# Seven-product sums moved to VectorE, |w| loads reordered, seven w2 tiles made ternary in FFN1

## The diff under test

The last sums of the output blocks leave GpSimd: VectorE now does eight additions per quad (six before), each with one operand read from PSUM, and GpSimd keeps the five weight sums. More |w| tiles are summed before FFN1 (74 full tiles instead of 68), the remaining 108 halves are spread over 36 quads instead of 120 over 56, and each quad's halves are issued before its w1 block. The w2 threshold is made at quad 38 instead of 58; both thresholds are begun earlier than they are finished. Seven w2 tiles instead of three are made ternary ahead of FFN2, all in FFN1, in quads 40 to 58, through a staging slot of their own; the load of the first 12 blocks of `hd` moves from quad 32 to behind them.

```diff
 W_KV0 = 6
-NW_KV = 22
+NW_KV = 26
 NW_Q = 32
-NW_WO = 14
+NW_WO = 16
...
-THR2_QUAD = 58
+THR2_QUAD = 38
...
-THR1_ITEM = 34
+THR1_ITEM = 30
 W1_PRE = 4
 PRE_ITEM = [48, 52, 56, 60]
-W2_PRE = 3
+PRE2_QUAD = [40, 43, 46, 49, 52, 55, 58]
+W2_PRE = 7
...
         if s == 0 and g == 0 and q < W2_PRE:
-            return mb8[:, (10 + 2 * q) * KB:(12 + 2 * q) * KB]
+            o = 2 * q * KB if q < 4 else (2 + 2 * q) * KB
+            return mb8[:, o:o + 2 * KB]
         return r38[:, q * 2048:(q + 1) * 2048]
...
+    w2_slot7 = r1f[:, 12288:14336]
+
+    def w2_stage(r):
+        if r < W2_PRE:
+            return w2_slot7
+        j = (r - W2_PRE) % 3
+        return maf[:, j * 2048:(j + 1) * 2048] if j < 2 else mcf[:, 0:2048]
+
+    def w2_signal(r):
+        return d_s7 if r < W2_PRE else (d_st[0], d_st[1], d_mc)[(r - W2_PRE) % 3]
+
     def w2_load_no(r):
-        return 16 * (N_ST[r % 3] + (32 if r % 3 < 2 else 0) + r // 3 + 1)
+        if r < W2_PRE:
+            return 16 * (r + 1)
+        j = (r - W2_PRE) % 3
+        return 16 * ((N_ST[j] + 32 if j < 2 else 0) + (r - W2_PRE) // 3 + 1)
...
+        def load_w2(r):
+            if r == 0:
+                e.wait_ge(d_x1[2], 16 * 5)
+            elif r < W2_PRE or r >= W2_PRE + 3:
+                e.wait_ge(v_w2, r if r < W2_PRE else r - 2)
+            elif r < W2_PRE + 2:
+                e.wait_ge(v_w1, 63 + r - W2_PRE)
+            else:
+                e.wait_ge(t_m, n_m(63, M3))
+                e.wait_ge(p_q, n_qs(31, Q2))
+            e.dma_start(out=w2_stage(r), in_=w2h[r // 16, r % 16]).then_inc(w2_signal(r), 16)
+
         for u in range(NU):
-            if 5 + u < NFC and u >= 1:
-                load_w1(4 + u)
             for h in w_behind_u(u - 1) if u >= 1 else ():
                 if h + 3 < NW_HALF:
                     load_half(h + 3)
-            if u == 32:
-                load_hid(0, 0, 0, 12, d_ha[0])
+            if u + 2 in PRE2_QUAD:
+                load_w2(PRE2_QUAD.index(u + 2))
+            if 5 + u < NFC and u >= 1:
+                load_w1(4 + u)
         load_w1(NFC - 1)
-
-        def load_w2(r):
-            if r < 2:
-                e.wait_ge(v_w1, 63 + r)
-            elif r == 2:
-                e.wait_ge(a_abs, NW_ALL)
-            else:
-                e.wait_ge(v_w2, r - 2)
-            e.dma_start(out=stage(r % 3), in_=w2h[r // 16, r % 16]).then_inc(d_st[r % 3], 16)
-
-        for r in range(3):
-            load_w2(r)
+        load_w2(W2_PRE)
+        load_w2(W2_PRE + 1)
+        e.wait_ge(v_w2, W2_PRE)
+        load_hid(0, 0, 0, 12, d_ha[0])
         e.wait_ge(t_m, n_m(62, M3))
         load_hid(0, 0, 12, 36, d_ha[1])
-        load_w2(3)
         e.wait_ge(t_m, n_m(63, M3))
+        load_w2(W2_PRE + 2)
         load_hid(0, 0, 36, 60, d_ha[2])
-        load_w2(4)
         e.wait_ge(d_hs[2], n_hs(31))
         e.wait_ge(d_hs[3], n_hs(31))
         load_hid(0, 0, 60, 64, d_ha[3])
-        e.wait_ge(v_q, n_q(63, VC12))
-        e.wait_ge(p_c, n_pc(63))
+        e.wait_ge(v_q, n_q(63, VC22))
         e.wait_ge(a_h, n_h(63, H22))
         e.wait_ge(d_hs[1], n_hs(31))
         for i in range(4):
-            load_w2(5 + i)
+            load_w2(W2_PRE + 3 + i)
             load_hid(0, 1, 16 * i, 16 * i + 16, d_hb[i])
-        for r in range(9, 64):
+        for r in range(W2_PRE + 7, 64):
             load_w2(r)
...
-        def last_sums(u):
-            e.wait_ge(v_q, n_q(u, VC12))
-            e.tensor_tensor(tq(u, 3), tq(u, 3), tq(u, 2), ALU.add).then_inc(p_c)
-            e.wait_ge(p_c, n_pc(u) - 1)
-            e.tensor_tensor(tq(u, 3), tq(u, 3), tq(u, 1), ALU.subtract).then_inc(p_c)
...
-                e.wait_ge(v_q, n_q(u - 2, VC12))
+                e.wait_ge(v_q, n_q(u - 2, VC22))
             product(u, M1, w_sum(j, 1), xsum(P, 0))
 
             if u < NU_CL + 2:
                 e.wait_ge(v_bs, 4 + 2 * P + 2)
             if not first:
                 e.wait_ge(a_c, n_c(u - 1, C1))
+                e.wait_ge(v_q, n_q(u - 1, VF2))
             product(u, M4, w_half_block(2 * j + 1, 1), xblk(P, 1, 0))
 
             if not first:
...
                 e.wait_ge(p_bs, P + 1)
             if not first:
                 e.wait_ge(a_c, n_c(u - 1, C5))
+                e.wait_ge(v_q, n_q(u - 1, VF1))
             product(u, M6, w_sum(j, 2), xsum(P, 1))
...
-            if i == THR1_ITEM - 1:
-                make_threshold(0)
+            if i == THR1_ITEM - 2:
+                begin_threshold(0)
+            if i == THR1_ITEM + 1:
+                finish_threshold(0)
...
-        def sum_c12(u):
+        def sum_m3(u):
             e.wait_ge(t_m, n_m(u, M3))
             e.tensor_tensor(tq(u, 2), PB[m_bank(u, M3)], tq(u, 2), ALU.add).then_inc(v_q)
+            e.wait_ge(v_q, n_q(u, VH2))
+            e.tensor_tensor(tq(u, 0), PB[m_bank(u, M3)], tq(u, 0), ALU.add).then_inc(v_q)
 
         for u in range(NU_CL, NU):
             j, P = u // 2, u % 2
             if u > NU_CL:
-                sum_c12(u - 1)
+                sum_m3(u - 1)
             if u == THR2_QUAD:
-                make_threshold(1)
+                finish_threshold(1)
             if j + 1 < 32:
                 tern_w1(2 * (j + 1) + P)
-            elif u == NU - 1:
-                tern_w2(0, 0)
 
             e.wait_ge(a_c, n_c(u, C5))
             if u >= NU_CL + 2:
                 e.wait_ge(a_h, n_h(u - 2, H22))
-            e.tensor_tensor(tq(u, 3), tq(u, 1), tq(u, 2), ALU.subtract).then_inc(v_q)
-            e.wait_ge(v_q, n_q(u, VD))
-            e.tensor_tensor(tq(u, 0), tq(u, 0), tq(u, 3), ALU.add).then_inc(v_q)
+            e.tensor_tensor(tq(u, 3), tq(u, 1), PB[m_bank(u, M5)], ALU.subtract).then_inc(v_q)
+            e.wait_ge(v_q, n_q(u, VF1))
+            e.tensor_tensor(tq(u, 3), PB[m_bank(u, M1)], tq(u, 3), ALU.add).then_inc(v_q)
             e.wait_ge(t_m, n_m(u, M6))
-            e.wait_ge(v_q, n_q(u, VG))
-            e.tensor_tensor(tq(u, 3), PB[m_bank(u, M6)], tq(u, 0), ALU.add).then_inc(v_q)
+            e.tensor_tensor(tq(u, 0), PB[m_bank(u, M6)], tq(u, 0), ALU.add).then_inc(v_q)
             e.wait_ge(t_m, n_m(u, M7))
-            e.wait_ge(v_q, n_q(u, VH))
-            e.tensor_tensor(tq(u, 0), PB[m_bank(u, M7)], tq(u, 0), ALU.add).then_inc(v_q)
+            e.wait_ge(v_q, n_q(u, VF2))
+            e.tensor_tensor(tq(u, 3), PB[m_bank(u, M7)], tq(u, 3), ALU.add).then_inc(v_q)
             e.wait_ge(t_m, n_m(u, M2))
             e.tensor_tensor(tq(u, 1), PB[m_bank(u, M2)], tq(u, 1), ALU.add).then_inc(v_q)
-        sum_c12(NU - 1)
-        for q in range(1, W2_PRE):
-            tern_w2(0, q)
+            e.wait_ge(v_q, n_q(u, VH1))
+            e.tensor_tensor(tq(u, 0), tq(u, 0), PB[m_bank(u, M2)], ALU.subtract).then_inc(v_q)
+            if u == THR2_QUAD - 1:
+                begin_threshold(1)
+            if u in PRE2_QUAD:
+                tern_w2(0, PRE2_QUAD.index(u))
+        sum_m3(NU - 1)
...
         def copy_product(u, i, k, slot):
             e.wait_ge(t_m, n_m(u, i))
-            if u >= NU_CL + 2 and k != C1:
-                e.wait_ge(p_c, n_pc(u - 2))
             if u >= NU_CL + 2:
                 e.wait_ge(a_h, n_h(u - 2, H22))
             e.activation(tq(u, slot), PB[m_bank(u, i)], AF.Copy).then_inc(a_c)
...
             copy_product(u, M4, C4, 1)
             copy_product(u, M5, C5, 2)
             if u > NU_CL:
-                e.wait_ge(p_c, n_pc(u - 1))
-                gelu(u - 1, 1, 1, tq(u - 1, 3))
+                e.wait_ge(v_q, n_q(u - 1, VC22))
+                gelu(u - 1, 1, 1, tq(u - 1, 0))
             for h in halves[1:]:
                 abs_half(h)
             if u > NU_CL:
                 store_hid(u - 1, 1)
             e.wait_ge(v_q, n_q(u, VF))
-            gelu(u, 0, 0, tq(u, 0))
+            gelu(u, 0, 0, tq(u, 3))
             e.wait_ge(v_q, n_q(u, VC21))
             gelu(u, 0, 1, tq(u, 1))
```

More of the change, by code:

```diff
@@ L301, in build_nc @@
     d_h = sems("d_h", 3)
+    d_s7, d_mc = sem("d_s7"), sem("d_mc")
     d_wq = sems("d_wq", 3)
@@ L321, in build_nc @@
                          "a_c", "a_ls2", "a_rs2")]
-    p_id, p_b2, p_bs, p_q, p_c = [sem(n) for n in ("p_id", "p_b2", "p_bs", "p_q", "p_c")]
+    p_id, p_b2, p_bs, p_q = [sem(n) for n in ("p_id", "p_b2", "p_bs", "p_q")]
     M1, M4, M5, M6, M7, M2, M3 = range(1, 8)
@@ L333, in n_c @@
         return 3 * (u - NU_CL) + i
-    VD, VG, VH, VF, VC21, VC12 = range(1, 7)
+    VF1, VF2, VH1, VF, VC21, VH2, VC12, VC22 = range(1, 9)
     def n_q(u, i):
-        return 6 * (u - NU_CL) + i
+        return 8 * (u - NU_CL) + i
     HF, H21, H12, H22 = range(1, 5)
@@ L351, in n_qs @@
         return 5 * (j - NU_CL // 2) + i
-    def n_pc(u):
-        return 2 * (u - NU_CL) + 2
     def m_bank(u, i):
@@ L365, in build_nc @@
     W_PREV = [max([b for b in range(i) if w_slot(b) == w_slot(i)], default=-1) for i in range(NW_FULL)]
+    W_LAST = [max(b for b in range(NW_FULL) if w_slot(b) == j) for j in range(3)]
```

(30 more changed lines are left out.)

## The program it belongs to

```python
# x: (4, 4096, 2048), 16 heads, 4 KV heads, D_FF = 8192
def attn(x, Wq, bq, Wk, bk, Wv, bv, Wo):
    q, k, v = x @ Wq.T + bq, x @ Wk.T + bk, x @ Wv.T + bv
    sq, sk = elu(q) + 1, elu(k) + 1              # per head; k, v repeated 4 times
    kv = einsum('bhsd,bhse->bhde', sk, v)
    norm = einsum('bhsd,bhd->bhs', sq, sk.sum(axis=2))
    return (einsum('bhsd,bhde->bhse', sq, kv) / (norm[..., None] + 1e-6)) @ Wo.T

def quant(w):                                    # ternary: -1, 0, 1
    return sign(w) * (abs(w) >= 0.7 * mean(abs(w)))

def ffn(x, w1, b1, w2, b2):
    h = gelu(einsum('bsd,fd->bsf', x, quant(w1)) + b1)
    return einsum('bsf,df->bsd', h, quant(w2)) + b2

x = layernorm(x + attn(x, ...))
x = layernorm(x + ffn(x, ...))
```

## Baseline

| what | value |
|---|---|
| time, median of 3 | 2589.59 us |
| profiled execution: its time, span of its slowest core | 2589.93 us, 2588.3 us |
| TensorE busy | 2424.7 us, 94% |
| VectorE, ScalarE, GpSimd busy | 1363.6, 706.8, 897.7 us |
| seven-product matmuls (line 758), count and idle before | 2400 + 960; 49.6 us before the 2400 |
| sums of abs(w), halves (line 1135), idle of ScalarE before them | 288.7 us, of it 286.4 us for DMA |
| granted clock, mean of 8 cores | 0.981 to 0.983 |
| DMA, mean over the span | 196 GB/s |

### Profiler output for the unedited kernel

The page is one execution under the profiler, slowest core; times in us unless marked ns, Lnnn a source line. Parts: engine busy times, 40 slices in busy tenths (PEclk is TensorE's granted clock), DMA queues, the critical chain, the costliest instruction groups (busy, mean ns, idle before and its releaser), DMA issues.

```text
span 2588.3 us, 32037 instructions; the slowest of 8 cores (2578.1 to 2588.3 us)
## 1 busy us (share of the span) xinstructions
PE 2424.7 (94%) x11300; PEld 1094.6 (42%) x11300; DVE 1363.6 (53%) x1275; ACT 706.8 (27%) x1121; POOL 897.7 (35%) x539
## 2 busy tenths in 40 slices
PE   4999999999999899999989989689999999799998
PEld 1444444444444344344434434234444444344443
DVE  1222344455587788878779797467567301200022
ACT  0233577733223445444444443000000000000000
POOL 3000000023345788879779787112112100100000
PEclk9999999999999999999999999799999999899999
DMA  9993587787445555556555544988677577612252
GB/s 161 219 230 130 127 201 194 182 270 265 166 181 185 205 200 199 195 207 228 198 190 214 205 166 149 323 278 280 197 256 233 162 259 254 213 55 76 82 187 114
DMA packets 107821, 507.03 MB, mean 196 GB/s; under 512 B 13072, under 2 KB 13072, under 8 KB 71440
## 3 DMA queue, kind: packets, MB, share of 16 engines
q1 hardware_dynamic: 51264, 323.55, 37.0%
q0 software_dynamic: 27600, 124.80, 18.3%
q10 hardware_dynamic: 28800, 56.64, 7.1%
HBM read 444.11 MB, written 98.57 MB: 210 GB/s over the span
## 4 chain that ended last, share of the span: by engine, by line
PE 66%; DMA 13%; DVE 12%; issue 4%; POOL 4%; ACT 1%; DVEq 0%; SPq 0%; ACTq 0%; POOLq 0%
PE PB L844 24%; PE PB L758 10%; PE PB L685 8%; PE PB L722 7%; PE PB L858 4%; PE PB L659 4%; PE PB L649 4%; DMA MB<-w2h 2%; DVE MC L948 2%; DMA MA<-w2h 2%; DVE RW L1058 2%; DVE MB L945 2%; PE PB L749 2%; DVE RW L1056 2%; DMA RW<-wvh 2%
## 5 line engine op out<-in xcount | busy, mean ns | idle before, releaser
L844 PE MATMUL PB<-R 128*128 128x512 fp8e4 x2640 | 588.1, 386 | 50.3 <-DVE R L948 32.5
L758 PE MATMUL PB<-R,RW 128*128 128x512 bf16 x2400 | 549.7, 385 | 49.6 <-POOL RW L561 30.6
L844 PEld LDWEIGHTS PB<-R 128*128 128x128 bf16 x2640 | 260.8, 99 | 376.5 <-issue 76.4
L758 PEld LDWEIGHTS PB<-R,RW 128*128 128x128 fp8e4 x2400 | 235.8, 99 | 346.4 <-issue 75.6
L561 POOL TENSOR_TENSOR RW<-MC 128x1024 fp8e4<-128x1024 fp8e4 x120 | 267.8, 2259 | 3.7 <-DVE MC L948 3.7
L1075 DVE TENSOR_TENSOR MC<-PB,MC 128x512 f32<-128x512 f32 x56 | 38.3, 684 | 402.3 <-PE PB L844 243.5
L685 PE MATMUL PB<-R,MB 128*128 128x512 bf16 x1024 | 231.1, 379 | 0.0
L758 PE MATMUL PB<-R,MC 128*128 128x512 bf16 x960 | 229.5, 382 | 0.0
L1135 ACT ACTIVATE MB<-MB 128x1024 f32<-128x1024 f32 x120 | 126.2, 1051 | 288.7 <-DMA MB<-w2h 286.4
L948 DVE SCALAR_TENSOR_TENSOR MC<-MA,thr,MB 128x2048 fp8e4<-128x2048 f32 x64 | 200.6, 3135 | 7.0 <-DVE MB L945 0.5
L588 POOL DMA_DIRECT2D zs<-MC x56 | 36.3, 648 | 446.3 <-DVE MC L1075 443.6
(11 more groups left out here) (134 smaller groups left out, 2698.7 us busy)
## 6 DMA issues: line engine op xcount, KB each, us to landing
MA<-w1h SPq DMA_DIRECT2D x125, 1024.0 KB, 5.9
MB<-w2h SPq DMA_DIRECT2D x120, 512.0 KB, 7.1
MA<-w2h SPq DMA_DIRECT2D x46, 1024.0 KB, 8.2
MB<-w2h SPq DMA_DIRECT2D x22, 1024.0 KB, 8.4
R<-xb POOLq DMA_DIRECT2D x32, 512.0 KB, 76.5
x1s<-R POOLq DMA_DIRECT2D x16, 1024.0 KB, 4.7
hd<-RW ACTq DMA_DIRECT2D x64, 256.0 KB, 2.2
hd<-R ACTq DMA_DIRECT2D x64, 256.0 KB, 2.2
```

What stands on the lines that cost most here:

```text
L758: ins = e.matmul(PB[m_bank(u, i)], w[:, dc * 128:(dc + 1) * 128], x[:, dc * 512:(dc + 1) * 512], start=(dc == 0), stop=(dc == 7))
L844: ins = e.matmul(PB[F2_BANK[P][cc]], hid(fc, P)[:, cc * 128:(cc + 1) * 128], w2q_sb(s, g, q)[:, j * 512:(j + 1) * 512], start=(fc == 0), s ...
```

## A guess before measuring

The prediction took TensorE to set the pace whenever fed, at 12.1 us per quad, its losses showing as waits. From 2590 us it took 40 us in FFN1 and 22 us at the start of FFN2: 2528 us, range 2500 to 2575 us.

## Timing with the edit

Run time went down by 3.7%.

The change makes the kernel faster: the ratio of the times is 0.9629, 95% interval [0.9609, 0.9648]. Four runs took 2490.5 to 2497.7 us, against 2589.0 to 2592.8 us before, about 96 us less. The forecast was 2528 us, range 2500 to 2575 us; the direction was right, the gain was half as large again as forecast.

A forecast was written before the change was run, and what follows sets the result against it.

The forecast's parts named there:

- 30.6 us for GpSimd's weight sums: FFN1, seven products: TensorE waits 30.6 us for GpSimd's weight sums, part of 57 us of waits in all.
- 18.9 us for ScalarE's copies: FFN1: TensorE waits 18.9 us for ScalarE's copies, which come in time once |w| halves no longer queue behind a w1 load.
- I leave 17 us of waits: FFN1: of 57 us of TensorE's waits 17 us stay, so 40 us are gained.
- VectorE barely fits: FFN1: VectorE needs about 11 us per quad against 12.1 us; three quads with seven w2 ternaries cost 37 against 36 us.
- Its price for a ternary, 1.65 + 3.23 us: FFN1: one ternary per quad costs VectorE 1.65 + 3.23 us, beside eight adds of 5.5 us.
- the slow matmuls, put at nothing in FFN1: FFN1: everything TensorE loses shows as its waits, 57 us; slow matmuls were counted only in FFN2, some 11 us.
- The start of FFN2: First part of FFN2: 32.5 us of waits for ternary w2 tiles and some 11 us of slow matmuls; 22 us come back.
- half of 43 us: Start of FFN2: four more early tiles, but loads still fill the DMA, so half of 43 us returns, 22 us.
- The strongest way to the other side: VectorE's slowed ternaries pass the pace, 13.2 us per quad against 13.0, and FFN2's start stays DMA-bound: 2602 us.

## Looking back

### Why the prediction was right in direction and too small in size

**The main cause is the order of two loads, not the work taken from GpSimd.** In the kernel before, the queue issued each quad's |w| halves behind a w1 load that waits for VectorE's ternary. ScalarE sums a half ahead of its copies of the products, so a late half made the copies late, and with them VectorE's sums, GpSimd's weight sums and the next products. With these two loads exchanged and nothing else, the kernel took 2516 to 2522 us, 70 of the 96 us gained, and its seven-product part 729 us instead of 801 us. With the exchange taken back from the changed kernel it took 2685 to 2691 us, 190 us more and slower than before the change; it is more there because the changed kernel has three halves in each of its first 36 quads, not about two.

**The other 24 us or so come from the early w2 tiles and the moved sums together.** With the order changed, the sums without the tiles gave 2517 us, and the tiles (with the new spread of |w| and the earlier threshold) without the sums 2522 to 2529 us: neither is better than the order alone. Both together gave 2490.5 to 2497.7 us.

**The prediction credited two causes side by side, 30.6 us for GpSimd's weight sums and 18.9 us for ScalarE's copies. That step was wrong.** It named the late halves, but only as the cause of the 18.9 us. A wait is put down to the engine that came last; GpSimd came last because it had started late: in the kernel before, its additions had waited 137.5 us for VectorE's late sums. With the order alone changed, GpSimd was busy 91% of the time with the same instructions, and TensorE waited for it nowhere. The sums moved alone gave 37 us on the kernel before, and nothing measurable on top of the new order (729.4 against 729.1 us in the seven products): the two are not terms to be added.

**The first term that failed: "I leave 17 us of waits".** The prediction left 17 of 57 us of waits in FFN1; the seven products had none after the change, and the threshold kept 1.7 us. No row gave the 17 us. The reason for it was that VectorE barely fits: 11 us per quad against a pace of 12.1 us, and 37 against 36 us over three quads with a w2 ternary. Its price for a ternary, 1.65 + 3.23 us, was read beside a GpSimd that was busy 79% of the time. With GpSimd at 41%, a ternary cost 1.36 + 2.47 us, three quads with a w2 ternary cost VectorE about 32 us (24 additions of 0.69 us and four ternaries of 3.83 us, an estimate), and it made all seven w2 tiles without one wait of the products. That the additions on GpSimd made the difference is shown with the order changed in both kernels: moving them took the second pass from 3.49 to 2.35 us. A duration read in the old kernel holds the contention that the change removes.

**The second term that failed: the slow matmuls, put at nothing in FFN1.** The prediction said that everything TensorE loses shows as its waits, and so had 57 us to win there (56 us, as the wait of 1.2 us at the other threshold lies before the stage). But the stage was 76 us above 60 x 12.08 us. The other 20 us are in matmuls that ran slow: TensorE's busy time was 745.9 us before and 726.3 us after, for 3369 and 3367 matmuls. 32 of them took 8.75 us behind a wait of 4.0 us, 7.07 us elsewhere, and the mean granted clock of the stage was 0.98, against 1.00 after. The prediction counted such a loss at the start of FFN2 and not here. Both terms together: 40 us forecast, 73.5 us measured in this stage.

**The start of FFN2 was right, its exact size partly luck.** Forecast 22 us, measured 21.7 us (first pass 104.7 to 83.0 us). The forecast took half of 43 us, 32.5 us of waits and 11 us of slow matmuls; no row gave the half. The waits did fall by half, from 32.5 (35.5 with two short waits that have a row of their own) to 16.2 us, but the matmuls of the pass ran nearly as slow as before: without its waits the pass took 69.2 us before and 66.8 us after. The seven tiles take TensorE through its first 24 us, and it runs without a wait for 38 us; then four waits of about 4 us follow, while VectorE waits 41.7 us for w2 loads (41.5 us before), at a DMA share of 0.86. The kernel with both the order and the sums but only three early tiles took 105.0 us here, so this part comes from the tiles.

**The strongest way to the other side did not happen; its mechanism is real, its price was not.** It said that VectorE would pass the pace, at 13.2 us per quad instead of today's 13.0, and gave 2602 us. The kernel before took 800.8 us for 60 quads, 13.35 us each, so 13.2 us would not even have been slower. With the sums put back as they were before, VectorE was over the pace of 12.1 us where w2 tiles are made ternary: busy 97%, the seven products 29 us longer, 2522 to 2529 us in all, still 60 us or more under the kernel before. Two things kept it away, though more additions went to VectorE. GpSimd's lost additions made the ternaries shorter, and an addition with an operand in PSUM took 0.69 us beside GpSimd, one from SBUF alone 1.29 to 1.86 us. The second is the smaller part: with two additions reading SBUF again and nothing else changed, the seven products took 10 us longer and the whole kernel about 5 us, no more than the noise.

**The range was too narrow at its low end.** It ended at 2500 us, a gain of 90 us. The trace of before held 76 us to win in the seven products alone, and 73.5 us of it was won; with 22 us in FFN2 that is already past the end of the range.

The Trainium skill, page "SBUF — State Buffer", section "Who interferes with whom", says that an instruction of VectorE with at most one input in SBUF, outside its two-port modes, does not contend with GpSimd. The traces agree: the eight additions stay at 0.68 to 0.69 us while GpSimd works, and two of them, given both inputs in SBUF, went to 1.29 and 1.86 us. The page also calls the port an exclusive lock that the second comer waits for; whether the longer durations here are such waiting or slower running, no run shows.

### What to carry to other kernels

In a queue that works in order, a load that waits for a slow consumer holds up every load behind it. Read the queue's own waits: here it stood 643.5 us at one kind of load and 0.2 us at the next, which is a sign that the second kind could have gone first; exchanging them was the whole edit for 70 us. Before you add up waits of one engine by their releasers, follow one quad in time back to the first late thing; several releasers can be one cause, and then its price is all of them plus the slow matmuls behind them (here 56 and 20 us).

### What the runs showed of the hardware that was not expected

- A ring of waits through VectorE, the load queue and ScalarE ran at its own period. With the halves behind the w1 loads and three halves in each quad it was 17.8 us per quad, against 12.1 us of TensorE's work, though between 1100 and 1200 us TensorE was busy 76 us, every other engine less, and the DMA share was 0.51. The granted clock was 0.88 there and matmuls ran slow (8 took 3.57 us behind a wait, 1.89 us elsewhere), but in the turn shown VectorE waited for none of them, so they are not what made the ring long.
- TensorE ran undisturbed beside engines that were nearly full: with the order alone changed, VectorE was busy 89% and GpSimd 91% of 500 us, at a granted clock of 1.00 and no wait of the products. With VectorE at 97%, where w2 tiles were made, it did wait, 20.1 us for weight sums.
- VectorE's two-input ternary pass took 2.35 us in the turn shown with the order put back, 2.47 us on average in the kernel after and 3.23 us before; GpSimd's weight sum took 2.05 us after and 2.23 us before. With the order changed in both kernels, taking two additions per quad from GpSimd made the instructions of both engines faster: 3.49 to 2.35 us and 2.44 to 2.01 us.
